# Moving the second half's exponential and probabilities, and one weights' load, in the ramp of a mixture-of-experts layer

### Which function is being tuned?

```python
def _L1_ffn_ref(hidden_states, gate_weight, gate_up_proj, down_proj):
    # 32 experts, TOP_K = 8, THRESHOLD = 0.8, HIDDEN = 256, INTER = 96
    x = hidden_states.reshape(-1, H)
    logits = x @ gate_weight.T
    probs = jax.nn.softmax(logits.astype(jnp.float32), axis=-1).astype(logits.dtype)
    top_vals, top_idx = jax.lax.top_k(probs, TOP_K)
    renorm = top_vals / jnp.clip(jnp.sum(top_vals, axis=-1, keepdims=True), 1e-12)
    cum = jnp.cumsum(renorm, axis=-1)
    num_keep = jnp.minimum(jnp.sum((cum < THRESHOLD).astype(jnp.int32), axis=-1) + 1, TOP_K)
    ...
    def body(acc, params):
        w_gu, w_d, ce = params
        gu = x @ w_gu.T
        g, u = jnp.split(gu, 2, axis=-1)
        h = jax.nn.silu(g) * u
        return (acc + h @ w_d.T * ce[:, None], None)
    out, _ = jax.lax.scan(body, jnp.zeros_like(x), (gate_up_proj, down_proj, combine.T))
    return out.reshape(B, S, H)
```

### Which lines change?

At step 7, ScalarE issues half B's exponential right after the silu instead of after the high parts of the held activations 0 and 1 and the split of the next weight chunk. On VectorE, half B's probabilities move from the end of step 7 to step 8, behind the low parts of the held activations 0 and 1. On SP, the load that belongs to step 7 (chunk 9) is issued before the first four steps' row loads instead of after them. The rest of the diff cuts the two methods so that this can be written.

```diff
-    def on_scalar(self, act, i):
-        self.silu(act, i)
+    def take_and_split(self, act, i):
         for j in self.tails[i]:
             self.take_hi(act, j)
         for p in self.split_with(i):
             self.split_hi(act, p)
 
-    def on_vector(self, dve, i):
+    def on_scalar(self, act, i):
+        self.silu(act, i)
+        self.take_and_split(act, i)
+
+    def take_los(self, dve, i):
         for j in self.tails[i - 1] if i else ():
             self.take_lo(dve, j)
+
+    def on_vector(self, dve, i):
+        self.take_los(dve, i)
+        self.split_and_multiply(dve, i)
+
+    def split_and_multiply(self, dve, i):
         for p in self.split_with(i - 1) if i else ():
             self.split_lo(dve, p)
         self.multiply(dve, i)
...
                 for i in range(N):
-                    moe.loads_at(sp, i)
+                    if i != 7:
+                        moe.loads_at(sp, i)
                     if i == 6:
                         route.store(sp, A)
+                        moe.loads_at(sp, 7)
                         for j in range(4):
                             moe.load_rows(sp, j)
...
                 for i in range(N):
-                    moe.on_scalar(act, i)
+                    moe.silu(act, i)
+                    if i == 7:
+                        route.exponential(act, B_)
+                    moe.take_and_split(act, i)
...
-                    elif i == 7:
-                        route.exponential(act, B_)
...
                 for i in range(N):
-                    moe.on_vector(dve, i)
+                    moe.take_los(dve, i)
+                    if i == 8:
+                        route.probabilities(dve, step, B_)
+                    moe.split_and_multiply(dve, i)
...
-                    elif i == 7:
-                        route.probabilities(dve, step, B_)
```

### What does the profiler show before the change?

The page is one execution under the profiler, slowest core; times in us unless marked ns, Lnnn a source line. Parts: engine busy times, 40 slices in busy tenths (PEclk is TensorE's granted clock), DMA queues, the critical chain, the costliest instruction groups (busy, mean ns, idle before and its releaser), DMA issues. The chain is left out here.

```text
span 1169.7 us, 17443 instructions
## 1 busy us (share of the span) xinstructions
PE 1039.1 (89%) x6052; PEld 827.0 (71%) x6052; DVE 801.3 (69%) x1373; ACT 607.4 (52%) x1215; POOL 260.3 (22%) x455
## 2 busy tenths in 40 slices
PE   4999479999999998999999997787877787999997
PEld 2887358998989897677777875454544565888886
DVE  4699966666666655756775557798999676556554
ACT  4222146655566554733455443699899553333332
POOL 0122224432344322011000011466775100000000
PEclk9999779999999999999999999699999898999999
DMA  4000001011110000243333210589999624333321
GB/s 166 14 10 0 1 28 36 2 36 36 36 36 0 36 10 25 85 129 86 114 101 101 84 44 1 95 178 180 180 173 184 137 83 123 111 117 104 104 64 54
DMA packets 154659, 90.74 MB, mean 78 GB/s; under 512 B 131552, under 2 KB 133216, under 8 KB 154336
## 3 DMA queue, kind: packets, MB, share of 16 engines
q1 hardware_dynamic: 154592, 89.87, 29.9%
HBM read 57.07 MB, written 1.31 MB: 50 GB/s over the span
## 5 line engine op out<-in xcount | busy, mean ns | idle before, releaser
L2306 ACT ACTIVATE qa_e<-qa_s,qa_shift,kv_sq 128x1024 int16<-128x1024 f32 x128 | 153.0, 1203 | 19.5 <-POOL qa_shift L2170 18.4
L2279 DVE TENSOR_REDUCE qa_top<-qa_s 128x1 f32<-128x1024 f32 x128 | 151.6, 1219 | 15.3 <-PE qa_s L2199 15.2
L2199 PE MATMUL qa_s<-kv_k_parts,hid 128*128 128x512 bf16 x256 | 80.7, 400 | 30.0 <-ACT qa_e L2306 25.1
L795 PE MATMUL ca_proj<-fT,ca_w 128*128 128x512 f32 x384 | 97.9, 401 | 0.0
L1343 PE MATMUL rb_moe_acc<-rb_moe_a,moe_slot 128*128 128x512 f32 x300 | 79.1, 400 | 6.7 <-DVE rb_moe_a L1389 6.4
L1324 PE MATMUL rb_moe_ps_g<-fT,moe_slot 128*128 128x512 f32 x300 | 81.1, 407 | 0.5 <-DVE moe_slot L1313 0.5
L795 PEld LDWEIGHTS ca_proj<-fT,ca_w 128*128 128x128 f32 x384 | 69.4, 188 | 14.4 <-issue 0.3
L1383 ACT ACTIVATE rb_moe_a<-rb_moe_m 128x512 fp32r<-128x512 f32 x50 | 31.5, 631 | 91.3 <-DVE rb_moe_m L1373 89.1
L1324 PE MATMUL rb_moe_ps_u<-fT,moe_slot 128*128 128x512 f32 x300 | 78.3, 396 | 0.0
L1383 ACT ACTIVATE tb_moe_a<-tb_moe_m 128x512 fp32r<-128x512 f32 x48 | 30.1, 632 | 91.2 <-PE tb_moe_acc L1343 78.5
L1343 PEld LDWEIGHTS rb_moe_acc<-rb_moe_a,moe_slot 128*128 128x128 f32 x300 | 55.9, 190 | 23.4 <-DVE rb_moe_a L1389 11.3
(11 more groups left out here) (376 smaller groups left out, 2363.8 us busy)
## 6 DMA issues: line engine op xcount, KB each, us to landing
moe_raw<-in_rb_moe_w SPq DMA_DIRECT2D x25, 384.0 KB, 3.7
moe_raw<-in_tb_moe_w SPq DMA_DIRECT2D x24, 384.0 KB, 3.1
ca_raw<-in_ca_w SPq DMA_DIRECT2D x8, 768.0 KB, 4.3
tb_moe_rows<-tb_moe_routes SPq DMA_DIRECT2D x32, 192.0 KB, 2.8
rb_moe_rows<-rb_moe_routes SPq DMA_DIRECT2D x40, 128.0 KB, 2.9
tb_moe_rows<-tb_moe_routes SPq DMA_DIRECT2D x32, 128.0 KB, 2.9
ca_raw_o<-in_ca_wo SPq DMA_DIRECT2D x8, 256.0 KB, 2.6
tb_moe_rows<-tb_moe_routes SPq DMA_DIRECT2D x32, 64.0 KB, 2.7
```

Of the source, the lines that this page charges most:

```text
L795: ins = nc.tensor.matmul(b[:], w[x][:, m, ch, h * DH:(h + 1) * DH], c.fT[y][:, ch, half * HALF:(half + 1) * HALF], start=(n + ch == 0), st ...
L2199: ins = nc.tensor.matmul(ps_s[i % 3][:, half * HALF:(half + 1) * HALF], a.q_now[t % 2][:, h, :], a.k_parts[:, h // 2, half * HALF:(half + ...
L2279: nc.vector.tensor_reduce(top[:, i % 4:i % 4 + 1], ps_s[i % 3][:], AX.X, ALU.max, negate=True).then_inc(top_done, 1)
L2306: nc.scalar.activation(e[i % n_e][:], ps_s[i % 3][:], ACT.Exp, bias=shift[:, i % 4:i % 4 + 1], scale=a.sq[:, t, h:h + 1], accum_out=total[ ...
```

### What were the times without the change?

| what | value |
|---|---|
| time, median of 3 runs | 1167.82 us (1167.14 to 1172.52) |
| the profiled execution's own time | 1171.45 us |
| its span in the profile | 1169.7 us |
| TensorE matmul busy | 1039.1 us, 89% of the span |
| VectorE busy | 801.3 us, 69% |
| ScalarE busy | 607.4 us, 52% |
| granted TensorE clock, mean | 0.963 of full speed |

### What did the forecast say?

TensorE stalls 6.97 us because VectorE waits for ScalarE's late exponential; VectorE's list then limits the gain. 974.2 + 1.4 + 11.9 = 987.5 instead of 993.1, gain 5.6 us: most likely 1162.3 us, range 1160.6 to 1165.4.

### Faster or slower?

The edit hardly moved the run time (-0.33%).

| | before | after |
|---|---|---|
| median of 20 runs | 1169.88 us (1167.14 to 1173.19) | 1166.03 us (1164.55 to 1167.06) |
| ratio of the times, 95% interval | | 0.9967 [0.9959, 0.9974] |
| the profiled execution's own time, its span | 1171.45 us, 1169.7 us | 1165.52 us, 1163.7 us |
| VectorE busy | 801.3 us | 801.4 us |

The kernel became faster by 3.85 us, 0.33%; the interval stands for 3.0 to 4.8 us. The work is the same.

A forecast was written before the change was run, and what follows sets the result against it.

The forecast's parts named there:

- the base: Whole kernel: the time from which the 5.6 us gain was taken off, giving 1162.3 us as most likely.
- the size of the gain: Ramp, turn of the routing weights: 974.2 + 1.4 + 11.9 = 987.5 instead of 993.1, a gain of 5.6 us.
- the mechanism: Step 7: the exponential moves into ScalarE's 2.20 us of idle time, so the first down products need hardly any wait.
- only a part of TensorE's 6.97 us stall is won: Ramp: VectorE still has probabilities (1.40 us) and everything up to the routing weights, so not all 6.97 us comes back.
- the low parts: VectorE, held activations: they run at about 972.9 to 974.2 us, where before they started at 979.87 and ended at 981.16.
- the stretch behind them: From the end of the low parts to TensorE's turn of the routing weights: 11.94 us before, 11.9 in the sum.
- half speed: TensorE after new idle gaps: the gain shrinks; after the long stall 12 down products took 5.49 us against 2.74 later.
- the wait behind the exponential: VectorE, second half's probabilities: waits 5.62 us; ScalarE first splits a chunk in flight for 6.14 us, until 975.95.
- The way to a slower kernel: Row loads delayed 4.4 us, another 12 products at half speed, 2.75 us: 7.1 against 5.6, 1169.3 us; slower 0.04.

### Why was the prediction right in its direction and wrong in its sum?

The prediction was 1162.3 us, 1160.6 to 1165.4: 1167.82 us less a gain of 5.6 us. Measured were 1166.03 us, 0.63 us above that range, and a gain of 3.85 us. Two terms of the sum failed, the base from which the gain was taken off and the size of the gain; the mechanism was right.

In what follows the ramp is the stretch from the first product of half B's logits to the start of the third pair of down products, and the load is that of chunk 9, whose split stood ahead of the exponential.

**The mechanism held.** The main cause of the gain is the exponential's place in ScalarE's list. Before, it stood behind the high parts of the held activations and behind the split of a weight chunk that was still being loaded; VectorE waited 5.62 us for it with the low parts behind it, and TensorE waited for those. With the exponential and the probabilities moved alone, and the load left where it was, the kernel took 1167.07 us against 1170.42 (ratio 0.9975, 0.9961 to 0.9988). With the load moved alone it took 1167.70 us (0.9984, 0.9974 to 0.9994). Both shorten the same wait of VectorE, and the whole change saves no more than 3.85 us, where the two ratios stand for 2.9 and 1.9 us.

**The step that only a part of TensorE's 6.97 us stall is won held too.** The list of VectorE sets the pace there. The stall ahead of the first down products became 0.41 us, and a new wait of 2.63 us arose ahead of the second pair. Filling 4.36 us of the stall in the kernel before with other products left its time where it was (1.0004, 0.9989 to 1.0018). Within the two traces that the prediction can be compared with, from half B's first logits product to the turn of the routing weights, the gain was 5.42 us where 5.6 were forecast. It is luck that this is so close, as two misses nearly cancel: the low parts ended 0.58 us later than forecast, most of it a wait of 0.46 us for a row load, and the stretch behind them was 0.4 us shorter than in the kernel before, where up products had come late behind half speed.

**The base was wrong.** The 5.6 us were worked out from the rows of one execution, which took 1171.45 us, and taken off the median of three others, 1167.82 us, which themselves lay between 1167.14 and 1172.52. Twenty runs put that median at 1169.88 us. This alone is 2.06 of the 3.73 us by which the time was missed; the rest is the gain. Taken off the execution that the rows came from, the sum would have been 1165.85 us. That this is so near to the measured 1166.03 is luck in part: on the mean of two traces the ramp after was 0.63 us longer than forecast, and it began 0.70 us earlier.

**The gain was mis-sized first by the wait behind the exponential.** It was read from one trace, as if it were a constant. The load took 6.14 us in that trace, 4.99 and 5.40 us in two other traces of the same kernel, and the ramp 33.23 us, then 31.55 and 32.39. On the mean the ramp before was 0.84 us shorter than the one the sum started from, about 0.7 us of it by the load's landing. Much of the load's time comes from its place: behind eight row loads it took 4.52 to 6.14 us in five traces, and issued ahead of them 3.2 to 4.3 us in three; in the profile of the kernel before, the loads of this layer's chunks take 3.1 us at the median. The Trainium skill (DMA: Bandwidth & Descriptors, Queues, rings and completion order) says that each DMA engine takes up the descriptors of a ring in their order; the traces agree, with 4.52 to 6.14 us for this load behind eight row loads, and with no wait of ScalarE for it once it was issued ahead of them. What makes it vary between executions was not settled.

**The gain was mis-sized next by half speed, which the prediction named but left out of the sum.** The prediction said that the gain shrinks if the new idle gaps leave TensorE at half speed. In one trace of the kernel after they did so where it cost nothing: after 2.63 us of idle time six down products took 2.35 us, and TensorE had time before the weights came. In another they did so where it cost 1.46 us: after 2.17 us of idle time the turn of the weights and the gate products behind it ran at half speed. Forecast was a ramp of 33.23 - 5.6 = 27.63 us; the two traces show 27.81 and 28.71, on the mean 0.63 us more. That is a balance: half speed and the one row wait lengthened it, and it was shorter where up products no longer came late. With 0.84 us from the wait, the forecast 5.6 us become 4.13 us, in line with the measured 3.85 (3.0 to 4.8). The Trainium skill (TensorE: Matmul & The Clock Gate, Part 1) says that the gate grants one of two speeds and that the point where it switches differs between runs of the same kernel. These two traces agree: with about the same gaps ahead of the second pair of down products, 2.63 and 2.47 us, the granted clock from 982 to 985 us was 0.61 of full speed in the first and 1.00 in the second, and from 987 to 989 us 1.00 and 0.50.

**The way to a slower kernel did not come.** The prediction's strongest one was that the load, issued ahead of the row loads, delays them by 4.4 us. In the ramp VectorE waited 0.46 us for one in the first trace of after and not at all in the second, and 0.49 us with the load moved alone.

What stays open: these are three traces of before and two of after, and the means above rest on them. The start of the ramp, behind code that is the same in all kernels, lay between 961.21 and 964.63 us in eight traces, and on the mean 0.94 us earlier in the two of after than in the three of before, so a part of the spread of the times comes from elsewhere. Most of that arises in the third layer, the quantized cross attention: the last down products of the second layer's experts start between 709.0 and 710.1 us in the eight traces, the last score products of the third layer between 912.1 and 915.6. Why was not followed.

### What carries over to other kernels?

A gain that is read from the rows of one execution belongs to that execution's own time: take it off that time, or ask how much of the wait every execution has. A wait that ends with a transfer queued behind other transfers can differ from one execution to the next (4.99 to 6.14 us for the same load here), and what the median gains by its removal is its typical size. A median of three runs can be off as well: here three that spread over 5.4 us gave one 2.06 us below that of twenty. Where an engine stalls, fill the stall before you count it as lost: if the time does not move, as here, another engine's list may well be the bound, and removing the wait there can move idle time to the next hand-over, where the clock may fall, as it did in both traces of the kernel after.

### What was not expected of the hardware?

- One load in the same place of the same program took 4.99, 5.40 and 6.14 us from its issue to the end of the wait for it.
- Idle gaps of TensorE of nearly the same length (2.63 and 2.47 us ahead of the second pair of down products) were followed by half speed in one trace of the kernel after (six products in 2.35 us) and by full speed in the other (1.65 us). An idle gap of 2.17 us ahead of the turn of the weights was followed by half speed in the second of them (four products in 1.04 us) and by full speed in the kernel with the filled stall (0.61 us).
- The span before the ramp varied by 3.4 us between traces, and the span behind it by less than 0.1 us (173.28 to 173.35 us in all eight, from spans that are given to 0.1 us).
